# Attention on eight cores: the sum of the exponentials in PSUM on VectorE, the low halves of the probabilities on GpSimd

### Which function is being tuned?

```python
x = x + xattn(layernorm(x), ctx)      # ctx: (2, 1024, 1024), x: (2, 512, 1024)
x = x + ffn(layernorm(x))

# xattn: 32 heads of 128, 8 heads of keys and values
kv = concatenate([context, latents], axis=1)          # 1536 rows
q, k = rms_norm(latents @ Wq, q_norm_w), rms_norm(kv @ Wk, k_norm_w)
v = kv @ Wv
scores = einsum('bhgqd,bhkd->bhgqk', qg, k) / sqrt(128)
probs = softmax(scores, axis=-1)
out = einsum('bhgqk,bhkd->bhgqd', probs, v) @ Wo

# ffn: 64 experts of rank 16, the best 16 of each row weighted by a softmax of their scores
out = einsum('nkr,kdr->nd', einsum('nd,krd->nkr', xf, A) * G[:, :, None], B) * 2.0
```

### Which lines change?

The running sum of a group's exponentials moves from GpSimd and two buffers in SBUF to VectorE and the bank `ps_den`. The first tile of a group is no longer copied: the second tile's addition reads both; the last addition writes `den` in SBUF. The low halves move from VectorE to GpSimd. The exponentials have three buffers for two. The two small products of a group, its sums and their spread, write the banks of `ps_c` (the last group of a half uses `ps_den`), with waits that order them among the chunks.

```diff
 BUSY_START, BUSY_NORM = 56, 32
 TAKEN = -3.0e38
+E_SLOTS = 3
 PIECE = 1024
 WROWS = PIECE // CW
...
         mx = sb("mx", [P, HPC, NCH])
         m4 = sb("m4", [P, HPC])
         diag = sb("diag", [P, 2, HPC, P], F16)
-        e32 = sb("e32", [P, 2, CW])
+        e32 = sb("e32", [P, E_SLOTS, CW])
         p_hi, p_lo = (sb(f"p_{n}", [P, 3, CW], F32R) for n in ("hi", "lo"))
-        den = sb("den", [P, 2, CW])
-        wqk = den[:, 0, 0:2 * DH].rearrange("p (i d) -> p i d", i=2)
+        den = sb("den", [P, CW])
+        wqk = den[:, 0:2 * DH].rearrange("p (i d) -> p i d", i=2)
         rden = sb("rden", [P, HPC])
         rdiag = sb("rdiag", [P, CW])
         o32 = sb("o32", [P, CW])
...
                 counts = CHUNKS_AT if n >= KT else CHUNKS_AT_0
                 return [(g, e) for e in range(sum(counts[:t]), sum(counts[:t + 1]))]
             return []
+        def after_sums(g):
+            return g % GRP >= 2
+        def chunk_bank(g, e):
+            slot = e + (e >= 2) + (e >= 4) if after_sums(g) else e
+            return ps_c[:, slot % 2, :]
+        def sums_bank(g):
+            return ps_den[:, 0, :] if g % GRP == GRP - 1 else ps_c[:, 0, :]
+        def spread_bank(g):
+            return ps_den[:, 0, :] if g % GRP == GRP - 1 else ps_c[:, 1, :]
+        def added(i):
+            return i // KT * (KT - 1) + max(i % KT, 1)
         def place(i):
...
                     if kind == "A":
                         i = half * TILES + n
-                        g = i // KT
-                        pool.wait_ge(s_exp, i + 1)
-                        if n % KT == 0:
-                            if g >= 2:
-                                pool.wait_ge(s_den, g - 1)
-                            nc.gpsimd.tensor_scalar(den[:, g % 2, :], e32[:, i % 2, :], 1.0, 1.0, ALU.mult, ALU.mult)\
-                                .then_inc(s_dsum, 1)
-                        else:
-                            pool.wait_ge(s_dsum, i)
-                            nc.gpsimd.tensor_tensor(den[:, g % 2, :], den[:, g % 2, :], e32[:, i % 2, :], ALU.add)\
-                                .then_inc(s_dsum, 1)
+                        pool.wait_ge(s_phi, i + 1)
+                        nc.gpsimd.tensor_tensor(p_lo[:, i % 3, :], e32[:, i % E_SLOTS, :],
+                                                p_hi[:, i % 3, :].bitcast(F32), ALU.subtract).then_inc(s_plo, 1)
                 layer_root(XT)
             @block.tensor
...
                     h, c = divmod(e, NCH)
                     i = g * CHUNKS + e
-                    if e >= 2:
-                        pe.wait_ge(s_max, i - 1)
-                    elif g % GRP == 0:
+                    if g % GRP == 0 and e < 2:
                         pe.wait_ge(s_kn, key_norm(g // GRP, KT - 1) + 1)
                         pe.wait_ge(s_kq, query_norm(g // GRP, GRP - 1) + 1)
+                    elif after_sums(g) and e in (2, 4):
+                        pe.wait_ge(s_max, i)
+                    elif after_sums(g) and e == 3:
+                        pe.wait_ge(s_rden, g - 1)
+                    elif after_sums(g) and e == 5:
+                        pe.wait_ge(s_onorm, g - 1)
                     else:
                         pe.wait_ge(s_max, i - 1)
-                    nc.tensor.matmul(ps_c[:, i % 2, :], q_t[:, g % GRP, 0, h, :],
+                    nc.tensor.matmul(chunk_bank(g, e), q_t[:, g % GRP, 0, h, :],
                                      k_t[:, 0, g % HPC, c * CW:(c + 1) * CW], start=True, stop=True)\
                         .then_inc(s_chunk, 1)
...
                 def denominator(g):
-                    pe.wait_ge(s_dsum, (g + 1) * KT)
-                    if g % GRP:
-                        pe.wait_ge(s_onorm, g)
-                    else:
-                        pe.wait_ge(s_kn, query_norm(g // GRP, GRP - 1) + 1)
+                    pe.wait_ge(s_dsum, added((g + 1) * KT - 1))
+                    if g % GRP < GRP - 2:
+                        pe.wait_ge(s_max, (g + 2) * CHUNKS + 1)
+                    elif g % GRP == GRP - 2:
+                        pe.wait_ge(s_max, (g + 2) * CHUNKS)
                     for h in range(HPC):
-                        last = nc.tensor.matmul(ps_den[:, 0, h:h + 1], den[:, g % 2, h * P:(h + 1) * P], ones[:, 0:1],
-                                                start=True, stop=True)
+                        last = nc.tensor.matmul(sums_bank(g)[:, h:h + 1], den[:, h * P:(h + 1) * P],
+                                                ones[:, 0:1], start=True, stop=True)
                     last.then_inc(s_den, 1)
                 def spread(g):
                     pe.wait_ge(s_rdiag, g + 1)
-                    nc.tensor.matmul(ps_den[:, 0, :], ones[:, :], rdiag[:, :], start=True, stop=True)\
+                    if g % GRP < GRP - 2:
+                        pe.wait_ge(s_max, (g + 2) * CHUNKS + 3)
+                    nc.tensor.matmul(spread_bank(g), ones[:, :], rdiag[:, :], start=True, stop=True)\
                         .then_inc(s_spread, 1)
                 def out_product(g, i):
...
                 def exponential(i):
                     act.wait_ge(s_score, i + 1)
-                    if i >= 2:
-                        act.wait_ge(s_plo, i - 1)
-                        act.wait_ge(s_dsum, i - 1)
-                    nc.scalar.activation(e32[:, i % 2, :], ps_s[:, i % 2, :], ACT.Exp, scale=exp_scale[:, :])\
+                    if i >= E_SLOTS:
+                        act.wait_ge(s_plo, i - E_SLOTS + 1)
+                        act.wait_ge(s_dsum, added(i - E_SLOTS))
+                    nc.scalar.activation(e32[:, i % E_SLOTS, :], ps_s[:, i % 2, :], ACT.Exp, scale=exp_scale[:, :])\
                         .then_inc(s_exp, 1)
                 def prob_hi(i):
                     act.wait_ge(s_exp, i + 1)
                     if i >= 3:
                         act.wait_ge(s_pv, i - 2)
-                    nc.scalar.activation(p_hi[:, i % 3, :], e32[:, i % 2, :], ACT.Copy).then_inc(s_phi, 1)
+                    nc.scalar.activation(p_hi[:, i % 3, :], e32[:, i % E_SLOTS, :], ACT.Copy).then_inc(s_phi, 1)
                 def out_copy(g):
...
                     dve.wait_ge(s_chunk, i + 1)
                     if e == 0 and g:
                         dve.wait_ge(s_m4, g)
-                    nc.vector.reduce_max(mx[:, h, c:c + 1], ps_c[:, i % 2, :], AX.X).then_inc(s_max, 1)
+                    nc.vector.reduce_max(mx[:, h, c:c + 1], chunk_bank(g, e), AX.X).then_inc(s_max, 1)
                     if e < CHUNKS - 1:
                         return
                     dve.wait_ge(s_max, i + 1)
...
                         m4[:, :].rearrange("p (h a) -> p h a", a=1).to_broadcast([P, HPC, P]), ALU.mult)\
                         .then_inc(s_diag, 1)
-                def prob_lo(i):
-                    dve.wait_ge(s_phi, i + 1)
-                    nc.vector.tensor_tensor(p_lo[:, i % 3, :], e32[:, i % 2, :], p_hi[:, i % 3, :].bitcast(F32),
-                                            ALU.subtract).then_inc(s_plo, 1)
+                def add_exponentials(i):
+                    g, t = divmod(i, KT)
+                    if t == 0:
+                        return
+                    dve.wait_ge(s_exp, i + 1)
+                    if i > 1:
+                        dve.wait_ge(s_dsum, added(i - t - 1 if t == 1 else i - 1))
+                    if t == 1 and g % GRP == 0:
+                        dve.wait_ge(s_kn, query_norm(g // GRP, GRP - 1) + 1)
+                    if t == KT - 1 and g:
+                        dve.wait_ge(s_den, g)
+                    before_it = ps_den[:, 0, :] if t > 1 else e32[:, (i - 1) % E_SLOTS, :]
+                    to = den[:, :] if t == KT - 1 else ps_den[:, 0, :]
+                    nc.vector.tensor_tensor(to, before_it, e32[:, i % E_SLOTS, :], ALU.add).then_inc(s_dsum, 1)
                 def invert(g):
                     dve.wait_ge(s_den, g + 1)
-                    nc.vector.reciprocal(rden[:, :], ps_den[:, 0, 0:HPC]).then_inc(s_rden, 1)
+                    nc.vector.reciprocal(rden[:, :], sums_bank(g)[:, 0:HPC]).then_inc(s_rden, 1)
                     dve.wait_ge(s_rden, g + 1)
                     if g:
                         dve.wait_ge(s_spread, g)
...
                 def out_norm(g):
                     dve.wait_ge(s_spread, g + 1)
                     dve.wait_ge(s_ocopy, g + 1)
-                    nc.vector.tensor_tensor(o32[:, :], o32[:, :], ps_den[:, 0, :], ALU.mult).then_inc(s_onorm, 1)
+                    nc.vector.tensor_tensor(o32[:, :], o32[:, :], spread_bank(g), ALU.mult).then_inc(s_onorm, 1)
                 def out_lo(g):
                     dve.wait_ge(s_ohi, g + 1)
...
                             invert(before(what, 3))
                         if before(what, 7) is not None:
                             out_lo(before(what, 7))
-                        prob_lo(half * TILES + n)
+                        add_exponentials(half * TILES + n)
```

### Where does the old version spend its time?

How to read it: one execution, slowest core, us unless ns; L and a number is a source line. 1 busy time by engine, 2 the same in 40 slices (tenths; PEclk the granted TensorE clock), 3 DMA queues, 4 the chain that set the end, 5 groups by cost and what they waited for, 6 DMA issues and landing times.

```text
span 648.0 us, 7946 instructions; the slowest of 8 cores (642.6 to 648.0 us)
## 1 busy us (share of the span) xinstructions
PE 608.8 (94%) x2888; PEld 436.8 (67%) x2888; DVE 462.1 (71%) x550; ACT 361.1 (56%) x485; POOL 250.4 (39%) x211
## 2 busy tenths in 40 slices
PE   4979999999999999899999999999999999898997
PEld 4867886787775556456888886787774555554776
DVE  2768556555577899989555656556568899989775
ACT  2447657445326667587455557445317667577443
POOL 0354545301206555556354436211106555456000
PEclk8989999999999999999999999999999999998989
DMA  6908944645420013142435644645420003132542
GB/s 186 305 36 257 306 151 146 209 135 183 140 73 26 0 33 130 66 129 84 144 98 162 196 130 162 196 153 172 130 66 1 2 32 130 65 131 97 180 134 94
DMA packets 22934, 82.17 MB, mean 127 GB/s; under 512 B 2544, under 2 KB 2800, under 8 KB 22896
## 3 DMA queue, kind: packets, MB, share of 16 engines
q1 hardware_dynamic: 20880, 76.03, 37.1%
q10 hardware_dynamic: 2016, 5.64, 2.5%
HBM read 79.04 MB, written 2.62 MB: 126 GB/s over the span
## 4 chain that ended last, share of the span: by engine, by line
PE 58%; DVE 22%; ACT 8%; POOL 5%; issue 4%; DMA 2%; ACTq 0%; POOLq 0%; DVEq 0%
PE ps_s L500 9%; PE ps_s L502 8%; PE ps_s L501 8%; DVE p_lo L1000 8%; DVE mx L985 3%; PE ps_wo L500 3%; PE ps_wo L502 3%; PE ps_wo L501 3%; DMA stage<-in_ctx_t 2%; PE ps_pv L500 2%; PE ps_pv L502 2%; PE ps_pv L501 2%; PE ps_c L615 2%; PE ps_c L500 2%; PE ps_c L501 2%
## 5 line engine op out<-in xcount | busy, mean ns | idle before, releaser
L482 POOL TENSOR_TENSOR den<-den,e 128x512 f32<-128x512 f32 x88 | 129.8, 1475 | 75.6 <-ACT e L786 72.4
L500 PE MATMUL ps_s<-w_hi,kv_hi 128*128 128x512 f32 x320 | 133.5, 417 | 7.7 <-DVE w_lo L365 7.4
L502 PE MATMUL ps_s<-w_hi,kv_lo 128*128 128x512 f32 x320 | 126.6, 396 | 0.0
L501 PE MATMUL ps_s<-w_lo,kv_hi 128*128 128x512 f32 x320 | 126.4, 395 | 0.0
L1000 DVE TENSOR_TENSOR p_lo<-e,p_hi 128x512 fp32r<-128x512 f32 x96 | 110.4, 1152 | 15.7 <-ACT p_hi L793 15.6
L365 DVE TENSOR_TENSOR s_lo<-stage,s_hi 128x1024 fp32r<-128x1024 f32 x68 | 87.1, 1298 | 35.3 <-ACT s_hi L360 33.9
L786 ACT ACTIVATE e<-ps_s,exp_scale 128x512 f32<-128x512 f32 x96 | 65.7, 685 | 59.0 <-PE ps_s L698 54.7
L360 ACT ACTIVATE s_hi<-stage 128x1024 fp32r<-128x1024 f32 x68 | 70.4, 1055 | 46.2 <-PE ps_pv L502 19.9
L365 DVE TENSOR_TENSOR kv_lo<-stage,kv_hi 128x1024 fp32r<-128x1024 f32 x56 | 69.4, 1240 | 15.6 <-ACT kv_hi L360 15.0
L500 PEld LDWEIGHTS ps_s<-w_hi,kv_hi 128*128 128x128 f32 x320 | 61.6, 193 | 21.2 <-DVE w_lo L365 9.5
L460 POOL TENSOR_TENSOR n<-kn,n 128x512 f16<-128x512 f32 x32 | 45.4, 1422 | 67.6 <-ACT n L843 67.6
(11 more groups left out here) (178 smaller groups left out, 1080.4 us busy)
## 6 DMA issues: line engine op xcount, KB each, us to landing
stage<-in_w_stream SPq DMA_DIRECT2D x76, 512.0 KB, 3.5
stage<-in_ctx_t SPq DMA_DIRECT2D x32, 512.0 KB, 3.9
stage<-in_w_kv SPq DMA_DIRECT2D x20, 512.0 KB, 3.7
stage<-x_s SPq DMA_DIRECT2D x17, 512.0 KB, 4.8
xr<-in_x ACTq DMA_DIRECT2D x4, 512.0 KB, 11.4
x_s<-xt ACTq DMA_DIRECT2D x4, 512.0 KB, 7.7
xo<-in_x ACTq DMA_DIRECT2D x1, 512.0 KB, 3.7
out<-y ACTq DMA_DIRECT2D x2, 256.0 KB, 2.1
```

What stands on the lines that cost most here:

```text
L482: nc.gpsimd.tensor_tensor(den[:, g % 2, :], den[:, g % 2, :], e32[:, i % 2, :], ALU.add)\
L500: nc.tensor.matmul(o, w[0], x[0], start=first, stop=False)
L501: nc.tensor.matmul(o, w[0], x[1], start=False, stop=False)
L502: return nc.tensor.matmul(o, w[1], x[0], start=False, stop=last)
```

### What were the times without the change?

| | |
|---|---|
| time, median of 3 runs | 683.13 us (649.58 to 695.08) |
| profiled execution: span of the slowest core | 648.0 us (cores 642.6 to 648.0) |
| TensorE busy | 608.8 us, 94% |
| VectorE busy | 462.1 us, 71% |
| ScalarE busy | 361.1 us, 56% |
| GpSimd busy | 250.4 us, 39% |
| chain that ended last | PE 58%, DVE 22%, ACT 8%, POOL 5%, issue 4%, DMA 2% |
| HBM traffic | 126 GB/s over the span |

### Faster or slower?

The edit saved 1.8% of the run time.

| | before | after |
|---|---|---|
| median of 5 runs | 664.10 us (649.58 to 695.08) | 638.68 us (637.73 to 671.35) |
| ratio, with 95% interval | | 0.9823 (0.9802 to 0.9844) |
| profiled execution, span of the slowest core | 648.0 us | 635.9 us |

Some executions of either kernel show a whole die at a lower granted clock and take longer (up to 45 us in this table), and the medians mix both kinds, so the ratio and all that follows go by the undisturbed ones (before, the lowest times are 649.58 and 651.71 us; after, 637.73, 637.93 and 638.68 us). By the ratio the change saves 1.8%, about 11.5 us; the profiled executions lie 12.1 us apart.

A forecast was written before the change was run, and what follows sets the result against it. VectorE was taken to bound the attention stages wherever TensorE was not at its own pace; of 19 us of TensorE waiting, 12 us come back, the rest of the kernel stays, so 649.6 us becomes 637 us, range 625 to 669.

The forecast's parts named there:

- VectorE decides wherever TensorE is not at its own pace: Both attention stages: VectorE, busy for 102.3 of 110 us, sets the time wherever TensorE is not at its own pace.
- some 19 us in the two stages are TensorE waiting: Both attention stages: TensorE waits some 19 us, nearly all in tiles where VectorE also splits weights or inverts sums.
- TensorE's own pace: Attention stages: one tile in 1.78 us, estimated at 102 us per stage against about 111.5 us.
- VectorE falls from 102 to about 76 us: Each attention stage: VectorE loses 48 low halves, 56 us, gains 44 additions, 30 us, and is busy about 76 us.
- The additions were put at 30 us: VectorE, each attention stage: 44 added additions with one operand in PSUM, taken from a 0.67 us row, 30 us.
- GpSimd's low half takes up to 1.5 us: GpSimd, attention stages: low halves replace sums of the same shape, 1.49 us each, below the 1.78 us of a tile.
- the chain behind it is just hidden: Attention tiles: exponential, high half, low half, value product take near 3.2 us against two tiles, 3.1 to 3.6 us.
- The feared stretch of GpSimd's instruction: Attention stages: GpSimd's subtraction stretches well past 1.5 us whenever VectorE's splits read the same memory; slower had chance 0.10.
- The 665 us given for that case: Whole kernel: value products wait about 0.5 us in half of 96 tiles, nothing is regained; slower had chance 0.10.
- The waits of the two small products on the chunks' banks: Attention stages, shared banks: these waits fall after maxima taken a tile earlier, so they were given nothing.
- two thirds of the 19 us come back: Both attention stages: about two thirds of TensorE's 19 us waiting is regained, 6 us a stage, 12 us in all.

### Why was the prediction nearly right in its sum, and which step of it failed?

The main cause of the measured gain: in the kernel before, VectorE was the limit wherever it also split weights or inverted sums, because each of its low halves read two operands from SBUF while GpSimd was adding, and took 1.17 us instead of 0.69. The change gives VectorE an addition with one operand in PSUM, 0.69 us. With GpSimd's additions simply left out of the kernel before (each group's sum is then its first tile alone), the same low halves on VectorE took 0.69 us and the kernel 629.4 us against 651 us beside it. With the running sum of the new kernel moved from PSUM to SBUF, 7 to 9 of the 11.5 us were gone (ratio 0.9931 against 0.9823). The gain is smaller than it could be: the small products of a group now write the banks of the chunk products that give the row maximum, and that sharing gave 5 to 7 us back.

- That VectorE decides wherever TensorE is not at its own pace, and that some 19 us in the two stages are TensorE waiting: right, and the size was close. Without GpSimd's additions the two stages took 199.9 us instead of 220.2, 20.3 us less. The working behind the 19 us had two misses that nearly cancel: the stages were put at 111.5 us each and last 110.1, and TensorE's own pace was put at 102 us each, where the second stage went down to 98.0 without the additions. Nor was all of it waiting: near the end of the second stage TensorE waited 2.14 us and then ran more than 3 us at half clock, 1.2 GHz instead of 2.4.
- "VectorE falls from 102 to about 76 us": the direction was right, the size was not, it fell to 85 us. The additions were put at 30 us and measured 32.5, as four of the 44 read both operands from SBUF and took 1.21 us. Not foreseen was that VectorE's other instructions with two operands in SBUF would grow beside GpSimd's subtractions: the twelve weight splits of a stage from 1.21 to 1.46 us. One of these, at 1.57 us, stands ahead of the maximum that TensorE waited for below.
- That GpSimd's low half takes up to 1.5 us, and that the chain behind it is just hidden: right. It took 1.30 us, and the value products waited for it for 0.7 us in the first stage and 1.3 us in the second. The feared stretch of GpSimd's instruction did not come; the longest was 1.44 us. The 665 us given for that case do not follow from its own terms: half a microsecond in 48 tiles is 24 us, and with nothing regained that makes 674 us.
- "The waits of the two small products on the chunks' banks fall after maxima that were taken a tile earlier, so I give them nothing": wrong, and this is the step that failed. The waits of the small products themselves cost nothing that the waits of TensorE show. But the sharing also changed which maximum a chunk waits for: the chunk product of tile 2 had to follow the maximum of the chunk one before instead of two before, and that maximum stood behind a weight split in VectorE's order. Once in each half TensorE was idle for 1.58 us and then ran at half clock. With this one maximum moved ahead of the split the kernel took 632.6 instead of 637.9 us (ratio 0.9716 against 0.9823); the same move in the kernel before changed nothing (ratio 1.0006). So the term put at nothing was 5 to 7 us.
- That two thirds of the 19 us come back, 12 us: the net was 11.5 us, so the number held, but by luck, as two misses cancelled. With the maximum moved, the two stages took 16.6 us less than in the kernel before, so most of the 20 us came back and not two thirds of 19, and 5 us of it were lost again at the bank. The forecast of 637 us was taken from 649.6 us, the lowest of the three times before, and not from their median of 683 us; read against the median it would promise 46 us, four times what the change is worth. The chance of a change within 2% was put at 0.47 and that of a larger gain at 0.43, and the gain was 1.8%.

The Trainium skill states in SBUF — State Buffer, section Who interferes with whom, that a VectorE instruction with two SBUF inputs contends with a GpSimd instruction that reads SBUF and that one with at most one SBUF input, outside the modes that use two ports, does not. The traces agree: the same addition took 0.68 to 1.83 us with two inputs in SBUF and 0.68 to 0.70 us with one.

### What carries over to other kernels?

Before moving work between VectorE and GpSimd, look at the spread of VectorE's two-operand instructions, shortest against mean. Here the low halves took 0.67 us at the shortest and 1.17 us in the mean, the difference was what GpSimd did to them, and an input in PSUM takes it away. When a change shares a buffer between two uses, redo the list of what every other user of that buffer now waits for, and look at where the awaited instruction stands in its engine's order; here one maximum behind one weight split cost about 5 of the 16.6 us that there were to gain in the two stages. When a kernel's times are spread, say which of them a forecast starts from.

### What did the runs show of the hardware?

A short idle time cost TensorE more than its own length. In the kernel after, TensorE finished a value product, ran eight products of one column (0.95 us from the first), was idle for 1.58 us, and came back with a granted clock of 0.50 for 3.1 us: products 0.43 us apart, 1.2 GHz instead of 2.4. In the kernel before, it was idle for 2.14 us near the end of the second stage, between products of full length, came back at 2.4 GHz, and 1.4 us later its granted clock fell to 0.50, 1.2 GHz, for more than 3 us. Where the idle time was 0.45 us, in the kernel with the maximum moved up, this row shows the clock undisturbed:

```profile
253.00:257.00 4.00, 3.55 (x16) 2.11 (x15) 3.82 (x8) 2.29 (x5) 2.92 (x2) 1.00 0.35 131
```

The interval of 4.71 us from one exponential to the next around the wait is 2.8 us longer than the 1.94 us with the maximum moved up, of which the idle time itself is 1.58 us. The Trainium skill gives, in TensorE: Matmul & The Clock Gate, section Wait — 56ns, not 53.3ns?, a start-to-start time of 512 columns divided by 1.2 GHz, 0.427 us, for products on the slow clock; the measured 0.43 us agrees.
